# Attention and spectral filter on one core: another order of the attention's operations, and the wr product in three passes of rounded parts

## The chip, the cores and the metric

One NeuronCore of a Trainium2 chip runs the whole program. The metric is the device time of one execution in microseconds (us), the median of several executions. The engines are TensorE (PE; PEld is its weight load), VectorE (DVE), ScalarE (ACT), GpSimd (POOL) and SyncE (SP), which here only issues DMAs. Each engine works through its own list of instructions in order and waits on semaphores.

## What is computed

The input x has 8 images of 128 channels and 32 x 32 pixels. The first layer is self-attention with a residual:

```
hn  = groupnorm(x) * norm_w + norm_b             # 16 groups
q, k, v = conv1x1(hn; wq, bq), (wk, bk), (wv, bv)
att = softmax(q^T k * 128**-0.5)                 # 1024 x 1024, for each image
x1  = x + conv1x1(v att^T; wp, bp)
```

The second layer filters x1 in the frequency domain with a kernel that depends on the image:

```
xf     = fftshift(fft2(x1, ortho))
center = mean over channels of |xf|, the middle 7 x 7
params = relu(center @ w1 + b1) @ w2 + b2        # a small MLP
kern   = anisotropic 7 x 7 Gaussian of params
filt   = conv(xf, kern, zero padding)            # real and imaginary part
out    = ifft2(ifftshift(wr @ filt)).real + x1
```

The filter commutes with wr, so the kernel multiplies wr with x1 itself, scales the result by the kernel's response in pixel space, and subtracts the terms that the zero padding leaves out at the border.

## The kernel before

**Rounded parts.** Most products are made of fp32r operands: a value is split into a rounded high part and the rest (names in H and L), and three passes high x high, high x low and low x high are added up in PSUM (`passes`). High parts are copied by ACT, low parts subtracted by DVE or POOL. Products with small operands, and the product with wr, are made of plain fp32 operands in one matmul, which the profile shows as two instructions.

**Attention, images 0 to 7.** `attention` runs the function `image(b, cur, prev, nxt)` of every engine for image 0, in a loop for images 1 to 6, for image 7, and once more for what is left of image 7 (`last_image`). Three images are in work at once: b itself (`cur`), the end of image p = b - 1 (`prev`) and the start of image b + 1 (`nxt`). The order within `image` is written out by hand for each engine. An image has 8 tiles t of 128 rows. For each tile PE makes the scores (`scores`, 6 matmuls, in two alternating PSUM places), DVE their negative maxima (`row_max`, L1402), ACT the exponentials (`exp`, L1059) into one of two tiles of E. Then the tile has to be transposed. Tiles 2, 3, 6 and 7 are turned by PE (`transposes`, L610), ACT and DVE take their parts out (`et_hi` L1067, `et_lo` L1418). Tiles 0, 1, 4 and 5 (`MOVED`) take another way: DVE turns blocks of 32 x 32 (`turn_blocks`, L1431), SP sends the tile to DRAM (`send`, L453) and brings it back in another order as four DMAs (`fetch`, L459), ACT rounds it (`moved_hi`, L1073) and POOL makes the low part (`moved_lo`, L1801). In image 0 tiles 0 and 1, in image 7 tiles 4 and 5 are turned by PE too. Tiles 4 and 5 of an image are fetched while the next image runs. `values` multiplies the transposed tiles with v in two halves h of four steps c; `normalise` (L1452), `out_hi` (L1036) and `out_lo` (L1795) make the input of `out_project`; `residual` (L1461) adds x; `x1_transposes` (L662), `x1_hi`, `x1_lo` and `analysis` (L675) give the features R of the border terms and of the 7 x 7 centre. `group_norm_...`, `hn`, `hn_hi`, `hn_lo` and `project` prepare q and k of image b + 1. `tokens` (L448) loads the transposed image for v; `send_sums` (L466) and `fetch_sums` (L471) spread the sums of the softmax by way of DRAM.

Each wait stands in front of the instruction that needs it. `scores(t)` waits for `exp(t-2)`, since it writes to the same PSUM place. On ACT `moved_hi(b, 1)` stands ahead of `exp(b, 4)`, and `moved_hi(b, 4)`, `et_hi(b, 7, 1)` and `moved_hi(b, 5)` stand last in an image, the exponential of the next image's tile 0 behind them.

**The second layer.** In `last_image` and behind it PE runs the wr products of x1 (`mixed_x(n, h)`: 16 halves of 512 columns, two PSUM banks in turn, taken out by ACT into GX, L1107), those of the features (`mixed_r(n)`: 8 instructions an image, taken out by ACT into RT, L1112), `r3`, and the small matmuls of the MLP between them. DVE runs the MLP as a chain of some 35 operations on 49 x 8 elements (`params`, `mlp_kernel`, L1655 to L1732); one of its steps, a power, is done by POOL (L1871, it waits for `v_n2` from L1682 and releases L1690). The chain ends in L1725 (`v_ex`); ACT takes the exponential, PE the sum (`p_sum`), DVE divides (K), PE spreads K (`p_k3`), and the filter's tables (`column`, `corner`) follow. Then come `khat`, `v3`, `vt` and, for each image, the synthesis `z` (18 matmuls), to which DVE adds (`result`, L1500) what POOL has multiplied (`k_x1`, L1814) and accumulated by DMA (L1816). `g_full` (L1485) is a DVE product of two SBUF operands.

POOL's list behind the attention is: `out_lo(p, 0)`, `out_lo(p, 1)`, `keep_x1(p, 0)` (L1806), the load of SYH (L1824), `keep_x1(p, 1)`, the clearing of G3 (L1864), three loads (L1865 to L1867), the power (L1871), eight `k_x1`.

Of the kernel before, what the change touches and what calls it, by code (L numbers as in the profile page):

```python
# [200 lines left out]
def attention_filter_kernel(nc, x, norm_w, norm_b, wq, bq, wk, bk, wv, bv, wp, bp, w1, b1, w2, b2,  # L201
# [4 lines left out]
    with ExitStack() as ctx:  # L206
# [29 lines left out]
        WRT = sb("WRT", [P, P])  # L236
        VEC = sb("VEC", [P, 6])
# [122 lines left out]
        def late(name, shape, column):  # L360
# [7 lines left out]
        KHAT = (E[:, 2 * N:3 * N], E[:, 3 * N:4 * N])  # L368
        RT = late("RT", [P, B * 4 * P], A_ETL)
# [15 lines left out]
            p_k3 a_k3 v_k3 g_g3z p_g v_g a_g3  # L385
# [46 lines left out]
        def _(sp):  # L432
# [89 lines left out]
        def _(pe):  # L522
# [281 lines left out]
            def image(b, cur, prev, nxt):  # L804
# [23 lines left out]
                if cur and not moved(b, 1):  # L828
                    transposes(b, 1, 0)
                    transposes(b, 1, 1)  # L830
                if prev:
                    values(p, 1, 0)
                    values(p, 1, 1)
                    out_project(p, 0, True, nxt)
                    values(p, 1, 2)
                if cur:
                    transposes(b, 2, 0)
                if prev:
                    x1_transposes(p, 0)
                    values(p, 1, 3)  # L840
                if cur:
                    transposes(b, 2, 1)
                if prev:
# [7 lines left out]
                if not prev:  # L851
                    pe.wait_ge(s["d_mlp"], 16 * 4)
                    mm(bank(PV_BANK)[0:NF, W1S_AT:W1S_AT + HID],
                       MISC[0:NK, M_SEL:M_SEL + NF], W1[:], True, True).then_inc(s["p_w1s"], 1)
                if cur:
                    scores(b, 4)
                    transposes(b, 3, 0)
                    scores(b, 5)
                    transposes(b, 3, 1)
                if nxt:  # L860
                    group_norm_variance(b + 1, MISC_BANK)
                if cur and not moved(b, 4):
                    transposes(b, 4, 0)
                if cur:
                    scores(b, 6)
# [4 lines left out]
                if cur and not moved(b, 4):  # L870
                    transposes(b, 4, 1)
                if cur:
                    values(b, 0, 1)
                if cur and not moved(b, 5):
                    transposes(b, 5, 0)
                if prev:
                    out_project(p, 1, True, nxt)
                if cur and not moved(b, 5):
                    transposes(b, 5, 1)
                if cur:  # L880
                    scores(b, 7)
                    transposes(b, 6, 0)
                if prev:
                    x1_transposes(p, 1)
                if cur:
                    transposes(b, 6, 1)
                    values(b, 0, 2)
                if nxt:
                    project(b + 1, QI, 0, "p_q", 0)
                    project(b + 1, QI, 1, "p_q", 0)  # L890
                    project(b + 1, KI, 0, "p_k", N)
                if cur:
# [1008 lines left out]
```

## Time and profile before

| | us |
|---|---|
| median of 3 runs | 387.15 (387.1 to 388.23) |
| profiled execution, its own time | 387.33 |
| its span, first to last instruction | 385.3 |
| PE busy | 361.6 (94% of the span) |
| DVE busy | 282.4 (73%) |
| ACT busy | 239.0 (62%) |
| POOL busy | 171.0 (44%) |
| DMA | 56.59 MB, mean 147 GB/s |

Busy time is what the records of an engine cover. Matmuls are pipelined: a matmul's record is longer than the distance to the next one, so the distance between starts is what a matmul costs, and the span counts from the first to the last instruction, 2.03 us less than the execution's own time. The granted clock of PE is 0.999 of full speed over the span. A bracket at the end of a timeline row gives the idle time of the engine before the instruction and what ended it.

### The profile page before, as it was taken

The numbers are of one execution on the slowest core, as the hardware profiler recorded it, in microseconds if no ns is written. First come the engines' busy times: TensorE is split into PE (matmuls) and PEld (weight loads), VectorE is DVE, ScalarE is ACT, GpSimd is POOL, SyncE is SP. The second block draws the span as 40 slices with busy tenths as digits, with TensorE's granted clock in tenths as the row PEclk, the third lists the DMA queues.
The fourth block names the chain that finished last, engine by engine and source line by source line (L and its number), as shares of the span: only waits on it lengthen the run. The fifth ranks groups of instructions, "written<-read, shape, count | busy, mean of one in ns | idle before, by whom it ended". The sixth has DMA issues, their size and how long they took to land.

```text
span 385.3 us, 6464 instructions
## 1 busy us (share of the span) xinstructions
PE 361.6 (94%) x2013; PEld 293.2 (76%) x2013; DVE 282.4 (73%) x495; ACT 239.0 (62%) x418; POOL 171.0 (44%) x132
## 2 busy tenths in 40 slices
PE   4969979999999999999999999999989899989996
PEld 2548658787788778887877887788878675779995
DVE  3879868989797899779897978997677235116663
ACT  1476755794877578567848775785686265563440
POOL 1013253754665283637545652836360331075660
PEclk9999999999999999999999999999999999999999
DMA  4921957184536726471845367264701092037787
GB/s 117 338 97 17 337 179 211 54 216 160 119 130 171 209 68 181 144 192 54 244 135 114 131 170 212 72 178 141 194 28 55 3 270 52 2 70 173 196 219 219
DMA packets 32224, 56.59 MB, mean 147 GB/s; under 512 B 6416, under 2 KB 21520, under 8 KB 31984
## 3 DMA queue, kind: packets, MB, share of 16 engines
q1 hardware_dynamic: 28960, 46.60, 40.2%
q0 software_dynamic: 1952, 9.13, 10.3%
q10 hardware_dynamic: 1296, 0.66, 0.6%
q8 instruction: 9, 0.15, 0.1%
q14 instruction: 7, 0.06, 0.1%
HBM read 33.04 MB, written 19.14 MB: 135 GB/s over the span
## 4 chain that ended last, share of the span: by engine, by line
PE 56%; DMA 20%; SPq 7%; DVE 5%; ACT 5%; issue 5%; ACTq 1%; POOL 0%; DVEq 0%
PE PS L524 45%; DMA ETL<-away 10%; DMA away<-E 7%; SPq L459 6%; PE PS L675 6%; PE PS L610 4%; DMA X<-in_x 3%; DVE E L1431 3%; ACT E L1059 2%; DVE NMX L1402 1%; PE PS L662 1%; ACT ETH L1067 1%; DMA VEC<-in_L_conv_bp 1%; DVE ETL L1418 1%; SPq L444 1%
## 5 line engine op out<-in xcount | busy, mean ns | idle before, releaser
L1801 POOL TENSOR_TENSOR ETL<-ETL,ETH 128x1024 fp32r<-128x1024 f32 x28 | 66.8, 2397 | 62.9 <-ACT ETH L1073 62.9
L1059 ACT ACTIVATE E<-PS,NMX 128x1024 f32<-128x1024 f32 x64 | 71.2, 1114 | 26.5 <-DVE NMX L1402 26.0
L1402 DVE TENSOR_REDUCE NMX<-PS 128x1 f32<-128x1024 f32 x64 | 77.1, 1207 | 2.5 <-PE PS L524 0.9
L1418 DVE TENSOR_TENSOR ETL<-PS,ETH 128x512 fp32r<-128x512 f32 x72 | 49.1, 684 | 11.4 <-ACT ETH L1067 10.7
L524 PE MATMUL PS<-ETH,VH 128*128 128x512 f32 x128 | 52.2, 408 | 0.0
L524 PE MATMUL PS<-ETL,VH 128*128 128x512 f32 x128 | 51.0, 399 | 0.0
L524 PE MATMUL PS<-KH,QH 128*128 128x512 f32 x128 | 43.3, 419 | 7.9 <-ACT E L1059 7.0
L524 PE MATMUL PS<-ETH,VL 128*128 128x512 f32 x128 | 50.4, 394 | 0.0
L1067 ACT ACTIVATE ETH<-PS 128x512 fp32r<-128x512 f32 x72 | 42.4, 593 | 8.8 <-PE PS L610 8.5
L610 PE MATMUL PS<-MISC,E 128*128 128x128 f32 x288 | 43.2, 274 | 3.4 <-DVE ETL L1418 2.4
L610 PEld LDWEIGHTS PS<-MISC,E 128*128 128x128 f32 x288 | 34.1, 140 | 13.4 <-issue 5.5
L524 PE MATMUL PS<-KL,QH 128*128 128x512 f32 x128 | 40.1, 395 | 0.1
L524 PE MATMUL PS<-KH,QL 128*128 128x512 f32 x128 | 39.8, 392 | 0.0
L1073 ACT ACTIVATE ETH<-ETL 128x1024 fp32r<-128x1024 f32 x28 | 29.6, 1059 | 14.9 <-DMA ETL<-away 14.8
L1431 DVE STREAM_TRANSPOSE E<-E 128x1024 f32<-128x1024 f32 x28 | 34.6, 1236 | 1.9 <-PE PS L524 1.5
L1795 POOL TENSOR_TENSOR HNL<-T,HNH 128x512 fp32r<-128x512 f32 x16 | 20.6, 1291 | 33.7 <-ACT HNH L1036 33.6
L1787 POOL TENSOR_TENSOR VL<-XTF,VH 128x512 fp32r<-128x512 f32 x16 | 20.7, 1292 | 31.5 <-ACT VH L1031 31.5
L524 PEld LDWEIGHTS PS<-KH,QH 128*128 128x128 f32 x128 | 20.7, 189 | 13.8 <-ACT E L1059 10.4
L1814 POOL TENSOR_TENSOR GX<-GX,E 128x1024 f32<-128x1024 f32 x8 | 19.4, 2419 | 24.5 <-ACT E L1101 24.5
L524 PEld LDWEIGHTS PS<-ETH,VH 128*128 128x128 f32 x128 | 24.1, 188 | 6.5 <-issue 1.3
L524 PEld LDWEIGHTS PS<-KL,QH 128*128 128x128 f32 x128 | 23.9, 188 | 6.3 <-DVE KL L1396 1.0
L524 PEld LDWEIGHTS PS<-KH,QL 128*128 128x128 f32 x128 | 24.0, 188 | 5.5
(192 smaller groups left out, 752.0 us busy)
## 6 DMA issues: line engine op xcount, KB each, us to landing
away<-E SPq DMA_DIRECT2D x28, 512.0 KB, 2.9
ETL<-away SPq DMA_DIRECT2D x112, 128.0 KB, 4.0
XTF<-in_xt SPq DMA_DIRECT2D x8, 512.0 KB, 4.9
RB<-sums SPq DMA_DIRECT2D x16, 256.0 KB, 4.5
GX<-X POOLq DMA_DIRECT2D x8, 512.0 KB, 4.6
X<-in_x SPq DMA_DIRECT2D x7, 512.0 KB, 7.8
out<-X SPq DMA_DIRECT2D x7, 512.0 KB, 4.3
ETH<-in_synh POOLq DMA_DIRECT2D x1, 1024.0 KB, 5.2
```

What stands on the lines that cost most here:

```text
L459: sp.dma_start(raw_tile(t)[32 * g:32 * g + 32, :] .rearrange("p (a n) -> p a n", a=4), away[MOVED.index(t)][:, :, g].rearrange("a j n -> j ...
L524: return pe.matmul(o, a, b_, start=start, stop=stop)
L610: ins = pe.transpose(bank(ET_BANK + k)[:, j * P:(j + 1) * P], e_tile(t)[:, c0:c0 + P], eye)
L675: ins = pe.matmul(out_, a, r.rearrange("c (k n) -> c k n", k=2), start=j == 0 and n == 0, stop=j == 3 and n == 2, skip_group_check=True)
L1059: act.activation(e_tile(t), s_bank(t), ACT.Exp, bias=NMX[:, t % 2:t % 2 + 1], accum_out=RS[:, t:t + 1]).then_inc(s["a_exp"], 1)
L1067: act.activation(et[:, h, 4 * k:4 * k + 4, i * P:(i + 1) * P], bank(ET_BANK + k).rearrange("p (j n) -> p j n", j=4), ACT.Copy).then_inc(s[ ...
L1073: act.activation(eth_rows(t), raw_rows(t), ACT.Copy).then_inc(s["a_hp"], 1)
L1402: dve.tensor_reduce(NMX[:, t % 2:t % 2 + 1], s_bank(t), AX.X, ALU.max, negate=True)\
L1418: TT(etl_rows(h)[:, 4 * i:4 * i + 4, j_].rearrange("p s j n -> p j s n"), bank(ET_BANK + k).rearrange("p (j s n) -> p j s n", j=4, n=32), ...
L1431: dve.transpose(block_tile(t).rearrange("p (g j n) -> p j g n", g=4, j=TILES), e_tile(t).rearrange("p (j g n) -> p j g n", g=4, j=TILES))\
L1787: TT(VL[:, 4 * k:4 * k + 4, :], xt_half(k), VH[:, 4 * k:4 * k + 4, :].bitcast(F32), ALU.subtract).then_inc(s["g_vl"], 1)
L1801: TT(low, raw_rows(t), eth_rows(t).bitcast(F32), ALU.subtract)\
```

## The change

Two things change. **The order** of operations in `image` is another one on all five engines; the operations themselves stay. In the loop (all of `cur`, `prev` and `nxt`; s = scores, v = values, T = transposes, b without an index) PE's order is

```
before: s0 s1 v(p,0,3) s2 s3 v(p,1,0) v(p,1,1) out(p,0) v(p,1,2) T2.0 x1T(p,0)
        v(p,1,3) T2.1 gn s4 T3.0 s5 T3.1 gnvar s6 v(0,0) v(0,1) out(p,1) s7
        T6.0 x1T(p,1) T6.1 v(0,2) Q0 Q1 K0 T7.0 K1 analysis0 T7.1 analysis1
after:  s0 s1 v(p,0,3) s2 s3 v(p,1,0) v(p,1,1) out(p,0) v(p,1,2) T2.0 x1T(p,0)
        T2.1 s4 gn T3.0 v(p,1,3) s5 T3.1 gnvar s6 out(p,1) s7 v(0,0) x1T(p,1)
        T6.0 v(0,1) v(0,2) T6.1 Q0 T7.0 analysis0 Q1 K0 K1 T7.1 analysis1
```

On ACT `moved_hi(b, 1)` moves behind `exp(4)` and `out_hi(p, 1)`, `value_hi(b, 0)` behind the two `et_hi` of tile 2, and `moved_hi(b, 4)` behind `high_half` and `et_hi(7, 1)`; `moved_hi(p, 5)` is now written as the first instruction of the next image. On DVE `turn_blocks(4)` moves ahead of `et_lo(3, 1)`, `residual(p, 1)` ahead of `group_norm_c`, `normalise(p, 1)` behind `row_max(4)`. On SP the two sends of tiles 4 and 5 are written at the start of the next image, and `send_sums(p, 0)` and `tokens(b)` stand between the fetch of tile 4 and the fetch of tile 5; `fetch_sums(p, 1)` stands ahead of the sends of tiles 0 and 1. On POOL `keep_x1(p, 0)` moves ahead of `hn_lo`, `keep_x1(p, 1)` ahead of `moved_lo(b, 4)`.

**The wr product of x1** is made of rounded parts: ACT writes the high part (`split_hi`, 16 activations), POOL the low part (`split_lo`, 16 subtractions), and `mixed_x` becomes three fp32r passes. wr itself is split once, in image 0. One `mixed_r` stands earlier: `mixed_r(3)` moves ahead of the wait for `a_ex`, and each later one moves up by one place. The diff, cut to its core (PE's order in `image` is the list above):

```diff
@@ -476,31 +488,29 @@
...
                 if prev and moved(p, 4):
+                    send(p, 4)
+                if prev and moved(p, 5):
+                    send(p, 5)
+                if prev and moved(p, 4):
                     fetch(p, 4)
+                if prev:
+                    send_sums(p, 0)
+                if cur and prev:
+                    tokens(b)
                 if prev and moved(p, 5):
                     fetch(p, 5)
                 if prev:
                     fetch_sums(p, 0)
-                if cur and prev:
-                    tokens(b)
-                if prev:
                     send_sums(p, 1)
+                    fetch_sums(p, 1)
                 if cur and moved(b, 0):
                     send(b, 0)
                 if cur and moved(b, 1):
                     send(b, 1)
-                if prev:
-                    fetch_sums(p, 1)
                 if cur and moved(b, 0):
                     fetch(b, 0)
                 if cur and moved(b, 1):
                     fetch(b, 1)
-                if cur:
-                    send_sums(b, 0)
-                if cur and moved(b, 4):
-                    send(b, 4)
-                if cur and moved(b, 5):
-                    send(b, 5)
...
@@ -690,12 +700,15 @@
             def mixed_x(n, h):
 
                 if n == 0:
+                    pe.wait_ge(s["g_wr"], 1)
                     pe.wait_ge(s["a_exp"], TILES * B)
                 else:
                     pe.wait_ge(s["a_gx"], 2 * n + h - 1)
                 pe.wait_ge(s["g_x1"], 2 * n + h + 2)
-                mm(bank(2 + h), WRT[:], X[:, n * N + h * HALF:n * N + (h + 1) * HALF], True, True)\
-                    .then_inc(s["p_gx"], 1)
+                pe.wait_ge(s["g_xs"], 2 * n + h + 1)
+                for m, (a, r) in enumerate(passes(WRH[:], WRL[:], mix_hi(n, h), mix_lo(n, h))):
+                    ins = mm(bank(2 + h), a, r, m == 0, m == 2)
+                ins.then_inc(s["p_gx"], 1)
 
@@ -932,10 +949,11 @@
             r3(2)
             mixed_x(5, 0)
             mixed_x(5, 1)
+            mixed_r(3)
             pe.wait_ge(s["a_ex"], 1)
             mm(A[0:NK, 64:64 + B], MISC[0:NK, M_ONES:M_ONES + NK], ML[:, ML_K, :], True, True)\
                 .then_inc(s["p_sum"], 1)
-            mixed_r(3)
+            mixed_r(4)
             pe.wait_ge(s["v_k"], 1)
             for g, w in enumerate((M_SEL, M_SELT)):
                 ins = mm(A[0:K_ROWS, K3_AT + g * B:K3_AT + (g + 1) * B],
@@ -1101,7 +1119,21 @@
                 act.activation(KHAT[n % 2][:, h * HALF:(h + 1) * HALF], bank(2 + h), ACT.Copy)\
                     .then_inc(s["a_kh2"], 1)
 
+            def split_hi(n):
+                for h in range(2):
+                    if n < 4:
+                        act.wait_ge(s["p_s"], TILES * B)
+                    elif n < 6:
+                        act.wait_ge(s["p_pv"], 2 * B)
+                    else:
+                        act.wait_ge(s["p_tr"], 2 * turn(B - 1, TILES - 1) + 2)
+                    act.wait_ge(s["g_x1"], 2 * n + h + 2)
+                    act.activation(mix_hi(n, h), X[:, n * N + h * HALF:n * N + (h + 1) * HALF],
+                                   ACT.Copy).then_inc(s["a_xs"], 1)
+
             def mixed_x(n):
+                if n + 2 < B - 1:
+                    split_hi(n + 2)
                 for h in range(2):
                     act.wait_ge(s["p_gx"], 2 * n + h + 1)
                     act.activation(GX[:, n * N + h * HALF:n * N + (h + 1) * HALF], bank(2 + h),
@@ -1142,9 +1174,11 @@
...
                 act.wait_ge(s["a_ur"], 1)
                 act.activation(UNUSED[:], ONE[:], ACT.Sqrt).then_inc(s["a_root"], 1)
+                split_hi(0)
                 out_hi(p, 0)
                 x1_hi(p, 0)
                 out_hi(p, 1)
+                split_hi(1)
                 mixed_x(0)
...
@@ -1180,60 +1215,58 @@
...
                 if cur and moved(b, 0):
                     moved_hi(b, 0)
                 if cur:
-                    et_hi(b, 2, 1)
+                    et_hi(b, 3, 0)
+                    exp(b, 4)
+                if prev:
+                    out_hi(p, 1)
                 if cur and moved(b, 1):
                     moved_hi(b, 1)
                 if cur:
-                    et_hi(b, 3, 0)
-                    exp(b, 4)
                     et_hi(b, 3, 1)
-                if prev:
-                    out_hi(p, 1)
+                    exp(b, 5)
...
                     project_hi(KH, N, 1, VEC[:, 3:4], "p_k", "a_kh", b + 1)
+                if prev:
+                    high_half(p, bank(MISC_BANK))
+                if cur:
+                    et_hi(b, 7, 1)
                 if cur and moved(b, 4):
                     moved_hi(b, 4)
-                if prev:
-                    high_half(p, bank(MISC_BANK))
-                if cur:
-                    et_hi(b, 7, 1)
-                if cur and moved(b, 5):
-                    moved_hi(b, 5)
...
@@ -1806,6 +1840,14 @@
                 pool.tensor_copy(lines(X[:, bass.ds(p * N + h * HALF, HALF)]), blocks(h))\
                     .then_inc(s["g_x1"], 1)
 
+            def split_lo(n, h):
+
+                pool.wait_ge(s["a_xs"], 2 * n + h + 1)
+                if n >= 2:
+                    pool.wait_ge(s["p_gx"], 2 * n + h - 3)
+                TT(mix_lo(n, h), X[:, n * N + h * HALF:n * N + (h + 1) * HALF],
+                   mix_hi(n, h).bitcast(F32), ALU.subtract).then_inc(s["g_xs"], 1)
+
...
@@ -1817,8 +1859,12 @@
                     .then_inc(d_kxx[n], 16)
 
             def last_image(p):
+                split_lo(0, 0)
+                split_lo(0, 1)
                 out_lo(p, 0)
                 out_lo(p, 1)
+                split_lo(1, 0)
+                split_lo(1, 1)
                 keep_x1(p, 0)
                 pool.wait_ge(s["p_pv"], 2 * B - 1)
@@ -1848,28 +1897,39 @@
...
+            for h in range(2):
+                split_lo(2, h)
...
+            for n in (3, 4):
+                for h in range(2):
+                    split_lo(n, h)
+            split_lo(5, 0)
             pool.wait_ge(s["g_one"], 3)
             pool.wait_ge(s["v_n2"], 1)
             TT(ML[:, ML_NR, :], ML[:, ML_N2, :], PLUS_HALF[0:NK, :].broadcast_to([NK, B]),
                ALU.pow).then_inc(s["g_nr"], 1)
+
+            split_lo(5, 1)
+            for n in (6, 7):
+                for h in range(2):
+                    split_lo(n, h)
...
```

## Rows read from the trace of the kernel before

**Rows 1.** Busy time by stretch, one round of the attention's loop (`x` counts instructions)

```profile
105.19:140.34 35.15, 34.74 (x184) 28.69 (x185) 30.57 (x51) 24.86 (x42) 18.71 (x14) 1.00 0.52 150
```

**Rows 2.** Timeline of PE, one round of the loop (start us, us, engine, line)

```profile
120.63 0.63 PE L524 MATMUL PS<-KH,QH 128*128 128x512 f32 x2
...
122.03 0.62 PE L524 MATMUL PS<-KH,QH 128*128 128x512 f32 x2
...
140.34 0.73 PE L524 MATMUL PS<-KH,QH 128*128 128x512 f32 x2 [0.41 <-ACT E L1059]
```

**Rows 3.** Timeline of ACT, the same round

```profile
120.81 1.06 ACT L1073 ACTIVATE ETH<-ETL 128x1024 fp32r<-128x1024 f32 x1 [0.42 <-DMA ETL<-away]
123.60 1.12 ACT L1059 ACTIVATE E<-PS,NMX 128x1024 f32<-128x1024 f32 x1 [1.74 <-DVE NMX L1402]
...
139.10 1.10 ACT L1059 ACTIVATE E<-PS,NMX 128x1024 f32<-128x1024 f32 x1
```

**Rows 4.** DMA issues of the token loads (KB each, median us to landing)

```profile
XTF<-in_xt SPq DMA_DIRECT2D x8, 512.0 KB, 4.9
```

**Rows 5.** Timeline of PE, image 7

```profile
281.20 0.66 PE L610 MATMUL PS<-MISC,E 128*128 128x128 f32 x4 [0.97 <-ACT E L1059]
```

**Rows 6.** Timeline of PE, one image's wr product of x1 and what follows

```profile
321.41 1.88 PE L524 MATMUL PS<-X,WRT 128*128 128x512 f32 x4
323.13 0.61 PE L524 MATMUL PS<-RT,SYF 112*128 112x128 f32 x4
```

**Rows 7.** Groups by line: ACT's rounding of 512 columns from SBUF (busy us, mean ns)

```profile
L1031 ACT ACTIVATE VH<-XTF 128x512 fp32r<-128x512 f32 x16 | 10.2, 638 | 22.1 <-PE PS L524 22.1
```

**Rows 8.** Timeline of ACT, POOL and PE behind the attention

```profile
296.62 0.20 ACT L1144 ACTIVATE CONST<-CONST 128x1 f32<-128x1 f32 x1
...
298.86 1.29 POOL L1795 TENSOR_TENSOR HNL<-T,HNH 128x512 fp32r<-128x512 f32 x1 [9.12 <-ACT HNH L1036]
...
300.25 0.45 PE L524 MATMUL PS<-HNH,WH 128*128 128x512 f32 x1
...
305.93 1.26 POOL L1795 TENSOR_TENSOR HNL<-T,HNH 128x512 fp32r<-128x512 f32 x1 [5.79 <-ACT HNH L1036]
...
309.19 0.61 POOL L1806 COPY X<-T 128x512 f32<-128x512 f32 x1 [0.90 <-DVE T L1461]
...
311.67 0.51 POOL L1867 DMA_DIRECT2D ETH<-in_gam  x1
...
320.71 1.68 POOL L1871 TENSOR_TENSOR ML<-ML,CONST 49x8 f32<-49x8 f32 x1 [8.53 <-DVE ML L1682]
```

**Rows 9.** DVE's product L1485, all eight: duration ns min/median/max, first and last start

```profile
L1485 DVE TENSOR_TENSOR GF<-GC,MISC x8: 618/1321/1899, 331.8 to 373.5; 112x448 f32<-112x448 f32 x8
```

**Rows 10.** Timeline of POOL and DVE around one of these products

```profile
357.46 2.39 POOL L1814 TENSOR_TENSOR GX<-GX,E 128x1024 f32<-128x1024 f32 x1 [2.60 <-ACT E L1101]
...
359.01 1.32 DVE L1485 TENSOR_TENSOR GF<-GC,MISC 112x448 f32<-112x448 f32 x1
```

**Rows 11.** Timeline of DVE, the MLP's chain

```profile
318.89 0.17 DVE L1664 SCALAR_TENSOR_TENSOR ML<-ML 49x16 f32<-49x16 f32 x1
...
322.42 0.16 DVE L1690 TENSOR_TENSOR ML<-ML 49x8 f32<-49x8 f32 x1 [1.44 <-POOL ML L1871]
...
323.48 0.16 DVE L1701 TENSOR_TENSOR ML<-ML 49x8 f32<-49x8 f32 x1
...
325.30 0.16 DVE L1725 TENSOR_TENSOR ML<-ML 49x8 f32<-49x8 f32 x1
```

**Rows 12.** Timeline of PE behind the MLP

```profile
328.50 1.13 PE L524 MATMUL PS<-K,ETH 96*112 96x16 f32 x7
...
336.21 1.04 PE L524 MATMUL PS<-WRT,R 128*112 128x128 f32 x8
...
338.39 0.71 PE L524 MATMUL PS<-RT,SYF 112*128 112x128 f32 x4 [0.92 <-ACT RT L1112]
...
342.75 0.71 PE L524 MATMUL PS<-RT,SYF 112*128 112x128 f32 x4 [0.99 <-ACT RT L1112]
```

More of the change, by code:

```diff
@@ L834, in image @@
                     out_project(p, 0, True, nxt)
+                if cur and not moved(b, 1):
+                    transposes(b, 1, 0)
+                if prev:
                     values(p, 1, 2)
+                if cur and not moved(b, 1):
+                    transposes(b, 1, 1)
                 if cur:
@@ L861, in image @@
                     group_norm_variance(b + 1, MISC_BANK)
+                if cur:
+                    scores(b, 6)
                 if cur and not moved(b, 4):
                     transposes(b, 4, 0)
+                if prev:
+                    out_project(p, 1, True, nxt)
+                if cur and not moved(b, 4):
+                    transposes(b, 4, 1)
                 if cur:
-                    scores(b, 6)
+                    scores(b, 7)
+                if cur and not moved(b, 5):
+                    transposes(b, 5, 0)
                 if not prev:
@@ L976, in _ @@
             khat(0, 1)
-            mixed_r(4)
+            mixed_r(5)
             v3(0)
@@ L982, in _ @@
             khat(1, 1)
-            mixed_r(5)
+            mixed_r(6)
             for i in range(B):
@@ L1165, in image @@
                     act.activation(WH[:, 2:3, :], WT[:, 2:3, :], ACT.Copy).then_inc(s["a_wh"], 1)
+                    act.activation(WRH[:], WRT[:], ACT.Copy).then_inc(s["a_wh"], 1)
+                if prev and moved(p, 5):
+                    moved_hi(p, 5)
                 if cur:
@@ L1182, in image @@
                     exp(b, 3)
+                    et_hi(b, 2, 0)
                 if prev:
@@ L1205, in image @@
                     et_hi(b, 4, 1)
+                if cur and not moved(b, 5):
+                    et_hi(b, 5, 0)
                 if cur:
@@ L1208, in image @@
                 if cur and not moved(b, 5):
-                    et_hi(b, 5, 0)
+                    et_hi(b, 5, 1)
                 if nxt:
                     hn_hi(b + 1, prev)
-                if cur and not moved(b, 5):
-                    et_hi(b, 5, 1)
-                if cur:
-                    et_hi(b, 6, 0)
                 if prev:
@@ L1218, in image @@
                 if cur:
+                    et_hi(b, 6, 0)
                     exp(b, 7)
@@ L1227, in image @@
                 if nxt:
+                    project_hi(QH, 0, 1, BQS[:, 0:1], "p_q", "a_qh", b + 1)
+                    project_hi(KH, N, 0, VEC[:, 3:4], "p_k", "a_kh", b + 1)
                     project_hi(KH, N, 1, VEC[:, 3:4], "p_k", "a_kh", b + 1)
-                if cur and moved(b, 4):
-                    moved_hi(b, 4)
                 if prev:
@@ L1234, in image @@
                     et_hi(b, 7, 1)
-                if cur and moved(b, 5):
-                    moved_hi(b, 5)
+                if cur and moved(b, 4):
+                    moved_hi(b, 4)
             attention(image, act)
@@ L1265, in _ @@
             k_hi(0)
+            mixed_r(4)
             mixed_x(6)
@@ L1272, in _ @@
             k_hi(1)
-            mixed_r(4)
+            mixed_r(5)
             v3_copy(0)
@@ L1279, in _ @@
             k_hi(2)
-            mixed_r(5)
+            mixed_r(6)
             for i in range(B):
@@ L1575, in image @@
                     row_max(b, 5)
-                    et_lo(b, 3, 1)
-                    keep_scale(b)
-                if cur and not moved(b, 4):
-                    et_lo(b, 4, 0)
                 if nxt:
@@ L1584, in image @@
                 if cur:
+                    et_lo(b, 3, 1)
                     row_max(b, 6)
+                if cur and not moved(b, 4):
+                    et_lo(b, 4, 0)
+                    et_lo(b, 4, 1)
+                if prev:
+                    residual(p, 1)
                 if nxt:
                     group_norm_c(b + 1)
-                if cur and not moved(b, 4):
-                    et_lo(b, 4, 1)
                 if cur and not moved(b, 5):
@@ L1593, in image @@
                     hn(b + 1)
-                if prev:
-                    residual(p, 1)
+                if cur and moved(b, 5):
+                    turn_blocks(b, 5)
                 if cur and not moved(b, 5):
                     et_lo(b, 5, 1)
-                if cur and moved(b, 5):
-                    turn_blocks(b, 5)
                 if cur:
```

101 lines of the change are left out of this document (51 added, 50 removed).

## The prediction

> **What bounds the kernel now.** I read the busy time by stretch first: one round of the attention's loop takes 35.15 us, in which PE is busy 34.74, DVE 30.57, ACT 24.86 and POOL 18.71 [rows 1]. PE is the bound there, and 0.41 us of a round are idle. PE's timeline tells where: all of it stands ahead of the scores of tile 6, which wait for ACT's exponential [rows 2]. That is `exp(4)`; it starts at 139.10 [rows 3], behind `moved_hi(1)`, which ACT had to do first. An instruction that follows a wait is also slow to start: the two matmuls at 140.34 are recorded with 0.73 us, those at 120.63 with 0.63 [rows 2]. What can be won in a round is so the 0.41 us and about 0.1 us for each wait that goes.
>
> At the seam of two rounds ACT's timeline shows the other late landing: `moved_hi(5)` waits 0.42 us for its DMA and ends at 121.87; the exponential behind it then waits 1.74 us longer, for DVE [rows 3]. So a landing there may come 1.7 us later before PE feels it.
>
> Behind the attention PE is the bound again, but its order is mixed with the MLP's chain on DVE, POOL's one power in its middle, and at the end `column` at 328.50, after which the tables, `khat` and `z` follow almost without idle time, but for 0.92 and 0.99 us in which `r3` waits for a copy of ACT [rows 12]. POOL has little to do there: its power starts at 320.71 after 8.53 us of idling [rows 8]. This is the stretch in which the change puts 16 subtractions on POOL.
>
> **The change, part by part.**
>
> *Order in the loop (6 rounds).* `exp(4)` now stands ahead of `moved_hi(1)`, so `scores(6)` no longer waits for tile 1's landing: -0.41 us and one restart, -0.1. New is `scores(7)` right behind `scores(6)` and `out_project(p, 1)`: it needs `exp(5)`, which follows `row_max(5)`, `moved_hi(1)` and `et_hi(3, 1)`; I charge one short wait, +0.1. Sum -0.4 a round, -2.4 in all. Bounds: at best 0.9 a round (the idle time and five restarts, an estimate from [rows 2]). At worst a loss: SP now sends the token load ahead of the fetch of tile 5, so the fetch lands later by something between nothing and that load's whole 4.9 us from issue to landing [rows 4]; beyond the 1.7 us of slack PE stops at `scores(2)`, which waits for `exp(0)` behind `moved_hi(5)`. So 0 to 3.2 us a round. I take 0: the load and the fetch share the DMA engines only for the load's data, and `turn_blocks(5)` and the sends come earlier with the shorter round. The other moved DMAs: `send_sums(p, 0)` and both `fetch_sums` go out later, behind fetches; `normalise`, which waits for them, stands behind two maxima and a block turn of the next round, so they are costed at nothing.
>
> *Image 0 to 1.* `exp(0)` of image 1 still stands behind both `moved_hi`, and DVE's maxima come sooner; the token load delays tile 5 here too. Nothing, with 1 us either way. *Image 7.* PE's turn of tile 4 waits 0.97 us for `exp(4)` [rows 5]; that goes, other waits come closer: -0.7 (0 to -1).
>
> *Three passes for one fp32 product.* Four instructions of one image take 1.72 us (321.41 to 323.13) [rows 6], a half 0.86. Six fp32r matmuls take 1.40 us (120.63 to 122.03) [rows 2], so three take 0.70. PE saves 0.16 x 16 = 2.6 us.
>
> *What pays for it.* ACT does 16 activations of 0.64 us [rows 7], 10 us in a stretch where it has room. POOL does 16 subtractions of 1.29 us, 20.6 us in all (`out_lo` at 298.86 is the same form) [rows 8], and they stand in its list ahead of things that others wait for. Step by step:
>
> 1. ACT is free at 296.8 [rows 8]; the first high part is there at 297.4, and POOL's `split_lo(0, ...)` run to 300.0. `out_lo(p, 0)` starts then and not at 298.86. PE stood at `out_project(p, 0)` at 300.25, right behind the old end of `out_lo` at 300.15 [rows 8]: it now waits 1.15 us, and the chain to `out_lo(p, 1)` shifts with it, whose end moves from 307.19 to 308.35.
> 2. From there to the end of the loads POOL had 312.18 - 307.19 - 0.90 idle = 4.1 us of work [rows 8]. With four subtractions in between, 5.2, it is done at 317.65. Five more, 6.45 us, stand ahead of the power: not before 324.1, against 320.71.
> 3. DVE's steps of the MLP have, most of them, two operands in SBUF (six from L1664 to L1682, fourteen from L1690 to L1725). Such an operation does not run beside POOL's tensor operations: the product L1485 takes 618 ns when POOL is idle and 1321 in the median [rows 9], and the row at 359.01 ends at 360.33, 0.48 us after POOL's operation at 359.85 [rows 10]; it had to wait until POOL was done. No row shows such a small operation beside POOL, so its wait lies between nothing and the rest of a subtraction. I take the latter, since the row is of the same engines and the same operands.
> 4. Then the chain advances by one or two operations for each subtraction. Of the six ahead of the power three run between POOL's subtractions 3, 4 and 5, each putting POOL back by its own 0.15 us, and the rest behind the last, at 324.6, about 0.2 us apart: the power runs from 325.2 to 326.9, 4.5 us later than before (322.39).
> 5. POOL starts the last five subtractions at once. DVE gets L1690 through behind the first, L1692 and L1693 behind the second, L1695 and L1696 behind the third, L1698 behind the fourth, and L1701 behind the fifth, at 326.9 + 6.45 + 5 x 0.15 = 334.1. From L1701 to the end of L1725 it needs 325.46 - 323.48 = 2.0 us as before [rows 11]: `v_ex` at 336.1 instead of 325.46, 10.6 later.
> 6. From `v_ex` to `column` it was 328.50 - 325.46 = 3.0 us; so `column` starts at about 339.1. PE has two halves of `mixed_x` and `mixed_r(3)` for this time and then stands still. The 1.6 us that the passes save up to there are swallowed by the wait.
> 7. Behind `column` it gains: one `mixed_r` less (1.04 [rows 12] less its drain, 0.9), three halves (0.5), and the waits of 0.92 and 0.99, since those copies are now made a place earlier: -3.3.
>
> Tail: 10.6 - 3.3 = +7.3. By no waiting at all in step 3, the power would end at 325.8, 3.4 later, and the tail would be +0.2; that is the other end.
>
> The Trainium skill (SBUF — State Buffer, "Who interferes with whom") says that a VectorE instruction with two SBUF inputs and a GpSimd instruction that reads SBUF exclude each other through a shared port, for the whole instruction. By that rule the size of the operation does not matter, and the sum is the +7.3; the trace agrees for the large product, and no row shows it for the small ones.
>
> **Sum.** -2.4 - 0.7 + 0 + 7.3 = +4.2 on the profiled execution's 387.33: 391.5. That execution is 0.2 above the median of the runs, so 391.3.
>
> **The rivals.**
>
> *The small operations don't wait* (the port decides only for long ones): tail +0.2, total 387.3 - 2.4 - 0.7 + 0.2 - 0.2 = 384.2, faster. For it: no row shows a small one waiting. Against it: [rows 9, 10]. It decides at the point where `column` starts: the gains are 3.1 + 3.3, so with `column` before 334.9 the change is faster. Chance 0.22.
>
> *The order brings all it can*, 0.9 x 6, 1.0 in image 7 and 1.0 at image 1, with the tail as forecast: 387.1 - 7.4 + 7.3 = 387.0, no change. For it: PE has work at each place where it waited. Against: DVE's 30.57 us of a round of 35.15 leave it little room [rows 1]. Chance 0.11.
>
> *Tile 5 lands too late*: the token load costs its whole 4.9 us less 1.7 in one round of two, about 1.6 a round, or 9.6, in place of -2.4. With half of the tail's cost it is 387.1 + 9.6 - 0.7 + 3.7 = 399.7, with less of a delay some 394. Chance 0.10.
>
> *The forecast* has 0.57; its own range is 388.5 to 394.5 (the attention between -5 and 0, the tail between 6 and 9, if DVE gets no turn at all between POOL's subtractions).
>
> **How the numbers follow.** 391.3 is the likeliest case. A measurement of this kernel can tell 0.3%, 1.2 us, from no change. Slower: nearly all of the forecast (0.52) and the late landing (0.10), 0.62. Faster: most of the first rival (0.19) and some of the second (0.05), 0.24. The same: 0.14. The range runs from 383.5, just below the first rival, to 394.5; a late landing in every round or a better attention on top of a free chain lie outside.
>
> **What would show it.** Step 1: `out_lo(p, 0)` 1.1 us later against `out_hi(p, 0)`, and PE's wait for it. Steps 2 and 4: POOL's power behind nine subtractions, near 325. Steps 3 and 5: operations such as L1690, L1692 or L1698 recorded with about 1 us instead of 0.16, each ending with a subtraction. Step 6: PE idle some 6 us ahead of `p_sum`. Step 7: no wait ahead of `r3`. In the loop: rounds of about 34.75 us and no wait at `scores(6)`. If the small operations keep 0.16 us beside POOL, step 3 is wrong and the time near 384; if `moved_hi(5)` ends more than 3 us into a round and `scores(2)` waits, the landing is at fault.

## The result, and the profile after

The changed kernel takes 404.86 us (median of five runs, 403.76 to 408.15) against 388.23 us before: 1.043 times, 95% interval 1.0387 to 1.0473. The forecast was slower by 4.2 us; it is slower by 16.6. The profiled execution took 408.15 us with a span of 406.3; it is the longest of the five, so its times lie a little above the median's. Where some executions of a kernel are longer than the rest at a lower clock, the ratio and its interval are of the others alone, while a median given beside them is of all.

The page's part with the busy time and the span in 40 slices, of the changed kernel:

```profile
PE 373.4 (92%) x2029; PEld 307.9 (76%) x2029; DVE 294.7 (73%) x495; ACT 245.5 (60%) x435; POOL 191.4 (47%) x149
...
PE   5879959998998999999999999989997975999996
...
PEclk9989979999999999999999999999999985569999
```

The row to look at is PEclk. But for a dip to 7 tenths in slice 6, it stands at or near full speed until slice 32, then falls to 8, 5, 5 and 6 tenths; in PE's row PE is busy at 9 tenths for part of that. Four columns of a span of 406.3 us are 41 us. The windows of the loop and of the tail (columns: stretch, its length, busy time of PE, PEld, DVE, ACT and POOL, granted clock, DMA share, GB/s):

```profile
95.80:131.58 35.78, 34.63 (x185) 28.48 (x185) 30.73 (x50) 24.67 (x42) 18.80 (x14) 1.00 0.52 150
131.58:166.67 35.09, 34.61 (x185) 28.47 (x185) 30.71 (x50) 24.68 (x42) 18.82 (x14) 1.00 0.50 148
...
324.00:341.30 17.30, 9.55 (x46) 7.49 (x45) 15.52 (x37) 9.10 (x22) 12.44 (x10) 0.73 0.38 89
341.30:349.50 8.20, 8.19 (x36) 7.29 (x36) 0.59 (x4) 2.16 (x5) 0.00 (x0) 0.50 0.00 0
349.50:362.50 13.00, 13.00 (x81) 11.94 (x81) 1.64 (x4) 4.46 (x10) 2.93 (x2) 0.50 0.01 1
```

Two things answer to [rows 1]. These two rounds take 35.78 and 35.09 us, and the five from 95.80 to 272.12 us 35.26 on average, not 34.75, so the loop brought nothing. And from 341.3 to 362.5 PE works without a pause at 0.50 of its clock, the lower of its two levels, 1.2 GHz; in the kernel before, the same work ran at 1.00.

**The loop.** ACT's timeline and PE's, at the seam ahead of the first of these rounds, to be held against [rows 3] and [rows 2]:

```profile
93.60 1.06 ACT L1091 ACTIVATE ETH<-ETL 128x1024 fp32r<-128x1024 f32 x1 [2.29 <-DMA ETL<-away]
94.56 1.10 ACT L1077 ACTIVATE E<-PS,NMX 128x1024 f32<-128x1024 f32 x1
```

```profile
95.80 0.73 PE L534 MATMUL PS<-KH,QH 128*128 128x512 f32 x2 [1.27 <-ACT E L1077]
```

The wait at `scores(6)` is gone as forecast, but `moved_hi(5)` now waits 2.29 us for its landing in place of 0.42, the exponential follows it without a gap where it waited 1.74 us for DVE before, and PE stands still for 1.27 us ahead of `scores(2)`. At image 1 the same wait is 4.69 us, and there the clock falls as well (the dip in slice 6):

```profile
55.00:60.00 5.00, 2.25 (x5) 1.82 (x6) 2.08 (x3) 3.41 (x6) 2.37 (x1) 0.55 0.17 59
60.00:65.00 5.00, 5.00 (x18) 3.97 (x17) 4.55 (x6) 1.87 (x4) 1.28 (x1) 0.77 0.78 269
65.00:70.00 5.00, 5.00 (x29) 4.25 (x29) 2.29 (x6) 2.67 (x6) 0.00 (x0) 1.00 0.55 154
```

**The tail.** POOL's timeline, then DVE's steps of the MLP, then PE's waits:

```profile
302.40 2.55 POOL L1848 TENSOR_TENSOR XSL<-X,XSH 128x512 fp32r<-128x512 f32 x2 [9.99 <-ACT XSH L1131]
304.89 1.28 POOL L1829 TENSOR_TENSOR HNL<-T,HNH 128x512 fp32r<-128x512 f32 x1
...
322.40 6.24 POOL L1848 TENSOR_TENSOR XSL<-X,XSH 128x512 fp32r<-128x512 f32 x5
329.93 1.68 POOL L1926 TENSOR_TENSOR ML<-ML,CONST 49x8 f32<-49x8 f32 x1 [1.29 <-DVE ML L1716]
331.59 6.14 POOL L1848 TENSOR_TENSOR XSL<-X,XSH 128x512 fp32r<-128x512 f32 x5
```

```profile
324.63 1.57 DVE L1698 SCALAR_TENSOR_TENSOR ML<-ML 49x16 f32<-49x16 f32 x1
326.24 1.18 DVE L1701 TENSOR_TENSOR ML<-ML 49x8 f32<-49x8 f32 x1
327.45 1.21 DVE L1704 TENSOR_SCALAR ML<-ML 49x8 f32<-49x8 f32 x1
328.58 0.15 DVE L1705 TENSOR_SCALAR ML<-ML 49x8 f32<-49x8 f32 x1
...
331.63 4.90 DVE L1724 TENSOR_TENSOR ML<-ML 49x8 f32<-49x8 f32 x1 [0.31 <-POOL ML L1926]
336.57 1.18 DVE L1726 TENSOR_TENSOR ML<-ML 49x8 f32<-49x8 f32 x1
```

```profile
306.23 0.50 PE L534 MATMUL PS<-HNH,WH 128*128 128x512 f32 x1 [0.79 <-POOL HNL L1829]
...
332.98 0.76 PE L534 MATMUL PS<-XSH,WRH 128*128 128x512 f32 x1 [2.31 <-POOL XSL L1848]
...
340.73 0.33 PE L534 MATMUL PS<-ML,MISC 49*49 49x8 f32 x2 [4.43 <-ACT ML L1293]
```

The operations of 0.16 us in [rows 11] take 1.2 to 1.6 us while POOL subtracts, 0.15 again where the fifth subtraction has ended (328.58), and one takes 4.90 us, over four subtractions in a row. From the power's end to that of `v_ex` it is 8.83 us (331.61 to 340.44) in place of 3.07. PE waits 2.31 us for the subtraction that POOL does behind the power, then 4.43 for the end of the chain, and comes out of the waits with half its clock: it is at 0.50 already from 332 to 334 us, behind the first of them.

### The profile page after: what moved, and what is told of

Read it like the earlier page. It is cut to its first block, busy times and chain, and to the rows that moved or that the text cites. A ratio compares the mean times of both kernels' runs of the same rounds, so it can differ in the third digit from the quotient of the medians.

```text
span 406.3 us, 6565 instructions
## 1 busy us (share of the span) xinstructions
PE 373.4 (92%) x2029; PEld 307.9 (76%) x2029; DVE 294.7 (73%) x495; ACT 245.5 (60%) x435; POOL 191.4 (47%) x149
## 4 chain that ended last, share of the span: by engine, by line
PE 70%; DVE 9%; DMA 8%; issue 4%; SPq 3%; ACT 2%; POOL 2%; ACTq 1%; DVEq 0%; POOLq 0%
PE PS L534 58%; PE PS L620 6%; PE PS L685 4%; DMA ETL<-away 3%; DVE NMX L1437 3%; DMA X<-in_x 2%; DMA away<-E 2%; PE PS L672 2%; ACT E L1077 1%; DVE ML L1724 1%; SPq L471 1%; DVE ETL L1453 1%; DMA VEC<-in_L_conv_bp 1%; SPq L456 1%; DVE E L1466 1%
## 5 line engine op out<-in xcount | busy, mean ns | idle before, releaser
L534 PE MATMUL PS<-KH,QH 128*128 128x512 f32 x128 | 44.8, 432 | 11.9 <-ACT E L1077 10.9
L620 PEld LDWEIGHTS PS<-MISC,E 128*128 128x128 f32 x288 | 35.1, 145 | 9.9 <-issue 4.5
L534 PE MATMUL PS<-KL,QH 128*128 128x512 f32 x128 | 41.1, 403 | 0.0
```

What stands on the lines that cost most here:

```text
L534: return pe.matmul(o, a, b_, start=start, stop=stop)
L620: ins = pe.transpose(bank(ET_BANK + k)[:, j * P:(j + 1) * P], e_tile(t)[:, c0:c0 + P], eye)
```

## The experiments

Ratios are to the kernel before, run on the same chip beside them (medians of 388.65 to 389.61 us). Four parts of the tail are compared by the lengths between the starts of four rows of each trace: DVE's first operation on the MLP's outputs, DVE's first behind `p_sum`, DVE's copy of the G columns (right behind the columns), and PE's last matmul:

| kernel | outputs to sum | sum to copy | copy to end | granted clock behind the sum |
|---|---|---|---|---|
| before | 8.15 | 4.71 | 50.62 | 1.00 |
| changed | 16.99 | 8.32 | 53.39 | 0.50 up to 362 us |
| wr product alone | 16.97 | 8.31 | 52.62 | 0.50 up to 358 us |
| no subtractions of images 2 to 7 | 8.62 | 4.75 | 47.39 | 1.00 |
| six fillings more | 16.07 | 6.10 | 47.39 | 1.00 |
| before, power 4 us later | 11.71 | 8.78 | 55.62 | 0.50 up to 352 us |
| before, power 10 us later | 17.85 | 8.89 | 55.62 | 0.50 up to 357 us |

### Which half of the change

One kernel keeps the attention's new order and takes the wr product, with its order behind the attention, from before; the other does the reverse.

> The attention's new order with the wr product, its subtractions and the order behind the attention as they were before. Theory A (the order by itself loses: exp(0) of image 1 stands behind a tile 5 that lands later, the seam waits of 1.27, 1.15, 0.48 and 0.22 us take back what scores(6) won, and the clock is low from about 54 to 62 us): 392 to 394, with PE idle over 4 us ahead of the first exponential of image 1. Theory B (the order is worth the 3.1 us of the forecast, and what the changed kernel loses there comes from the wr product's new work in image 0): 385.

> The wr product in three passes with the attention's order of before. Theory A (DVE's small steps are shut out by POOL's subtractions, and PE, left waiting, then runs at half its clock): 398 to 401, +10 to +13, with the granted clock near 0.50 for some 20 us or more ahead of and behind column. Theory B (shut out, but no fall of the clock without the later start): 395, the +7.3 of the forecast.

The order alone: 390.3 us, ratio 1.0006 (0.9958 to 1.0054). It was neither of the two: no gain or loss clear of noise. The wr product alone: 404.03 us, 1.0379 (1.0301 to 1.0458), theory A with its fall of the clock, and some 3 us above its time. So nearly all of the loss is the wr product's, and the 3.1 us forecast for the order are missing.

### POOL's subtractions

```
-            for n in (3, 4):
-                for h in range(2):
-                    split_lo(n, h)
-            split_lo(5, 0)
```

and likewise those of images 2, 5, 6 and 7.

> The changed kernel without POOL's twelve subtractions of images 2 to 7; their passes read the low parts of images 0 and 1 again. PE's passes and ACT's rounded copies stay. Theory A (POOL's subtractions hold DVE, DVE holds PE, the idle PE loses its clock): all of it goes, 387 to 391, clock 1.00 behind 302 us, small operations of DVE at 0.16 us again. Theory B (ACT's sixteen copies and the three passes hold PE as well): 396 or more, and DVE's chain is free but PE waits for ACT.

388.74 us, ratio 0.9966 (0.9924 to 1.0008): theory A. The same DVE steps without them:

```profile
323.83 0.17 DVE L1698 SCALAR_TENSOR_TENSOR ML<-ML 49x16 f32<-49x16 f32 x1
...
324.22 0.16 DVE L1704 TENSOR_SCALAR ML<-ML 49x8 f32<-49x8 f32 x1
...
327.36 0.16 DVE L1724 TENSOR_TENSOR ML<-ML 49x8 f32<-49x8 f32 x1 [1.44 <-POOL ML L1920]
```

Twelve instructions of POOL, and PE's waits for what they write, carry the loss behind the MLP's outputs: from there to the end it takes 60.76 us without them, 78.70 with them and 63.48 before. ACT's copies and PE's passes carry none of it. The next kernel only moves four of them:

```
             split_lo(5, 1)
+            pool.wait_ge(s["v_ex"], 1)
             for n in (6, 7):
```

> The changed kernel with POOL waiting for v_ex before the four subtractions of images 6 and 7, so that behind the power only one subtraction stands beside DVE's chain. Theory A (the subtractions shut DVE out): the 4.90 us operation behind the power shrinks to about 1.3, v_ex comes 4 us earlier, the time falls by 4 to 400 or 401, and by up to 12 if PE's clock then stays up. Theory B (DVE's chain is late for the power's late start alone): 404 to 406, PE waiting for the held low parts in addition.

The 4.90 us operation takes 1.23, and `v_ex` comes 4.2 us behind the power in place of 8.8: shut out, as theory A has it. Its four runs lie far apart, 389.87, 391.03, 400.52 and 404.91 us, with mean granted clocks of 0.987, 0.989, 0.966 and 0.958. In the profiled one (391.03) PE still waits 2.31 us for the subtraction behind the power, but no longer ahead of `p_sum`; the clock is 0.55 from 330.0 to 333.6 us and 1.00 from there. The two long runs have no trace; their lower mean clocks would fit a fall that lasted, but that is not shown.

### The half clock by itself

Two kernels give PE something to do in its waits, old fp32 products whose result is overwritten:

```
+                if 2 * n + h < 12:
+                    mm(bank(2 + h), WRT[:], X[:, n * N + h * HALF:n * N + (h + 1) * HALF], True, True)
                 pe.wait_ge(s["g_xs"], 2 * n + h + 1)
```

> The changed kernel with the old fp32 product of each half (0.86 us) put in ahead of the wait for its low part, for images 0 to 5: PE has work where it stood still, its result is overwritten. Theory A (the half clock, not the wait alone, is 8 to 10 us of the loss): the granted clock stays at 1.00 from 319 us on, or falls for a shorter time, and the time falls to 396 to 400 although PE does 10 us more. Theory B (the clock costs little, the chain sets the end): 405 to 412.

406.54 us, 1.0443 (1.0369 to 1.0517): theory A missed, and the time lies where theory B had it. It does not decide between them, as PE still stood still for 2.42 us ahead of `p_sum`, and its clock was 0.50 from 342 to 358 us. With six fillings more, ahead of the three waits that were left:

> The run with old products ahead of the waits for the low parts, with six more of them (0.86 us each): four ahead of PE's wait for a_ex, one ahead of that for v_k, one ahead of that for v_k3. Theory A (the half clock costs about 9 us, and it comes from PE standing still ahead of p_sum): the clock stays at 1.00 behind 300 us, the step from the first sum of the MLP to the copy of the G columns takes 4.7 to 6 us in place of 8.3, the rest to the end 47.4 in place of 53; 396 to 398 in all, faster than the changed kernel although PE does 15 us more. Theory B (the clock falls whatever PE does there, or the filling costs what it brings): 403 to 408.

401.74 us, 1.0339 (1.0283 to 1.0395). The clock stayed up:

```profile
327.60:343.70 16.10, 15.91 (x65) 10.03 (x66) 13.59 (x36) 9.47 (x22) 10.95 (x9) 1.00 0.19 40
343.70:350.00 6.30, 6.30 (x45) 4.75 (x46) 0.88 (x6) 2.05 (x5) 0.00 (x0) 1.00 0.00 0
350.00:360.00 10.00, 10.00 (x100) 9.17 (x99) 2.19 (x5) 6.52 (x17) 3.68 (x3) 1.00 0.01 2
```

Behind the sum it is 8.2 us shorter than the changed kernel (53.49 against 61.71), though PE does more there; the fillings cost 3.1 us between the first wr product and the MLP's outputs (16.96 against 13.83), so that the total stays above theory A. The reverse is cleaner: the kernel before, untouched but for memsets ahead of POOL's power, which make the chain late. (Two DVE steps beside them are held too, but in the run with four they end at 323.86, well before the power at 327.63.)

```
+            pool.wait_ge(s["g_g3z"], 1)
+            for i in range(4):
+                pool.memset(G3[:], 0.0).then_inc(s["g_idle"], 1)
+                pool.wait_ge(s["g_idle"], i + 1)
             TT(ML[:, ML_NR, :], ...
```

> The kernel before, with ten memsets of 128x1024 (0.94 us each by the trace) ahead of POOL's power, behind its wait for DVE: nothing but a chain that is 9.5 us late. Theory A (a PE left idle so long loses its clock for some 20 us beyond): 388 + 9.5 + 7 to 9 = 404 to 407, clock 0.50 across the columns and corners. Theory B (late is late, and no more): 397 to 398.

> The same with four memsets, 3.8 us. Theory A with the fall only behind a long stillness: 388 + 3.8 = 392, clock 1.00, as PE's idle stretches of up to 2 us in the other runs left it up. Theory A with the fall from a short one too: 399 to 401. Theory B: 392.

Ten memsets: 410.03 us, 1.0567 (1.0507 to 1.0628). Four: 402.09 us, 1.0364 (1.0303 to 1.0424). Both by theory A, 3 and 1 us above it, the short one by the form in which a short wait is enough. PE's row and the windows of the run with four:

```profile
331.00 0.25 PE L524 MATMUL PS<-ML,MISC 49*49 49x8 f32 x2 [4.33 <-ACT ML L1259]
```

```profile
324.00:331.00 7.00, 2.67 (x11) 1.12 (x9) 2.69 (x19) 2.44 (x6) 3.48 (x3) 1.00 0.00 0
331.00:336.00 5.00, 5.00 (x19) 3.64 (x19) 0.69 (x4) 1.19 (x4) 0.00 (x0) 0.53 0.01 3
336.00:340.00 4.00, 4.00 (x17) 2.94 (x17) 0.00 (x0) 1.09 (x2) 0.00 (x0) 0.50 0.00 0
340.00:352.00 12.00, 11.96 (x70) 9.12 (x69) 1.72 (x4) 3.85 (x8) 1.24 (x1) 0.51 0.00 0
```

A wait of 4.33 us is paid once as itself and then again: the two steps behind it take 4.07 and 5.00 us longer, 9.1 in all (8.78 - 4.71 and 55.62 - 50.62), and with a wait of 10.39 us hardly more, 9.2. At this place the price is that of the fall and does not grow with the wait. It is not the same everywhere: behind the wait of 4.69 us at image 1 of the changed kernel the clock is at 1.00 again from 65 us, 7 us behind the wait's end at 57.75, and in the run below that moves the subtractions, behind a wait of 4.23 us that ends at 320.26, from 330:

```profile
320.00:323.00 3.00, 2.74 (x26) 2.48 (x27) 0.37 (x2) 2.97 (x6) 0.91 (x1) 0.65 1.15 246
323.00:326.00 3.00, 3.00 (x15) 2.48 (x14) 1.16 (x8) 1.70 (x5) 0.00 (x0) 0.50 0.65 141
326.00:330.00 4.00, 4.00 (x22) 3.45 (x20) 2.95 (x18) 3.04 (x7) 2.97 (x3) 0.78 0.00 0
330.00:335.00 5.00, 4.41 (x31) 3.75 (x30) 2.62 (x14) 2.98 (x7) 3.32 (x4) 1.00 0.39 108
```

What decides how long the half clock lasts, these runs do not show.

### The token load

The first kernel is the new order alone with one load moved; the second has `exp(b, 0)` ahead of `moved_hi(p, 5)` in its place.

```
-                if cur and prev:
-                    tokens(b)
                 if prev and moved(p, 5):
                     fetch(p, 5)
+                if cur and prev:
+                    tokens(b)
```

> The attention's new order alone (the wr product as before), but with the token load behind the fetch of tile 5 again. Theory A (the load ahead of the fetch makes tile 5 land some 3 us later, moved_hi(5) then stands ahead of exp(0), and this eats what the order wins): ACT's waits for tile 5 at the seams fall from 1.3 to 2.7 us to under 1, PE's waits ahead of scores(2) go, 386 to 387.5, below the order alone. Theory B (the seam is limited by DVE's maxima, not by the landing): no difference from the order alone, 389 to 390.

> The attention's new order alone, with exp(0) of an image ahead of moved_hi(5) of the image before it on ACT. Theory A (the late landing holds exp(0)): PE's waits of 0.6 to 1.8 us ahead of scores(2) go, and the wait of 4.4 us at image 1 shrinks to 3 or less; 386 to 388, unless the products of tile 5 wait in their place. Theory B: 389 to 390.

The load behind the fetch: 380.13 us, ratio 0.9779 (0.9743 to 0.9816), better than its own theory. The exponential ahead: 387.54 us, 0.9956 (0.9926 to 0.9986), a part of it; PE then waits 0.37 to 0.39 us at every seam. ACT at a seam of the first, and three of its rounds:

```profile
187.90 1.06 ACT L1087 ACTIVATE ETH<-ETL 128x1024 fp32r<-128x1024 f32 x1 [0.51 <-DMA ETL<-away]
189.26 1.12 ACT L1073 ACTIVATE E<-PS,NMX 128x1024 f32<-128x1024 f32 x1 [0.30 <-DVE NMX L1426]
```

```profile
87.00:121.55 34.55, 34.55 (x185) 28.42 (x185) 30.75 (x50) 24.78 (x42) 18.71 (x14) 1.00 0.49 150
121.55:156.10 34.55, 34.55 (x185) 28.42 (x186) 30.74 (x50) 24.74 (x42) 18.75 (x14) 1.00 0.51 154
156.10:190.65 34.55, 34.55 (x185) 28.45 (x186) 30.72 (x50) 24.88 (x42) 18.72 (x14) 1.00 0.49 150
```

PE is busy for the whole of each round, which takes 0.6 us less than before; no idle time is left in it. At image 1 it waits 1.61 us in place of 4.69 in the changed kernel. The slack of this seam is the second row's 0.30 us; at others of the run the same wait for DVE is up to 0.93. Whether the price belongs to the load or to the new order, and whether it is paid in the changed kernel too, two more runs tell: the changed kernel with the load moved back, and the kernel before with the load moved ahead.

> The changed kernel with nothing but the token load moved behind the fetch of tile 5. Theory A (the load's place costs 9 us here too, beside what the subtractions cost): 394 to 397, the tail unchanged with its half clock. Theory B (the tail's chain swallows it, or the seams have another cause beside the wr product's work): 400 to 405.

> The kernel before with nothing but the token load moved ahead of the fetch of tile 5. Theory A (the load delays tile 5 by some 3 us, beyond the slack of 1.7 us): 1 to 2 us a round, 397 to 402. Theory B (the old order has the slack for it): 388 to 391.

The changed kernel with the load behind the fetch: 398.84 us, 1.0233 (1.0189 to 1.0278), 6 us less than with it ahead, a little short of theory A. The kernel before with the load ahead: 398.22 us, 1.0234 (1.0196 to 1.0273), 9.6 more than before: theory A. `moved_hi(5)` at a seam there:

```profile
92.70 1.06 ACT L1073 ACTIVATE ETH<-ETL 128x1024 fp32r<-128x1024 f32 x1 [3.62 <-DMA ETL<-away]
```

### What could be had

Four kernels look for a better version: `mixed_r` a place earlier in the kernel before and nothing else; the subtractions where POOL idles (0 and 1 between the two `out_lo`, 2 to 5 ahead of the power with more room for low parts, 6 and 7 behind `v_ex`); the new order with the load behind the fetch and `mixed_r` together; and, to see what three passes could bring at best, the changed kernel with the load behind the fetch and without the subtractions of images 2 to 7.

> The kernel before with one thing of the change alone: mixed_r(3) ahead of p_sum and each later mixed_r a place earlier. Theory A (the two waits of r3 for ACT's copy, 0.92 and 0.99 us, go and nothing takes their place): 1.5 to 2 us below before. Theory B (another wait takes their place): no difference.

> The wr product in three passes with the attention's order of before, and the subtractions where POOL idles and DVE's chain is not under way: images 0 and 1 between out_lo(p,0) and out_lo(p,1), images 2 to 5 ahead of the power with room for their low parts in two more places of SBUF, images 6 and 7 behind v_ex; the memset and one load of a table go behind the power. Theory A (where the subtractions stand decides, not that they are there): PE waits for POOL no more than before, the clock stays up, 385 to 387. Theory B (those ahead of the power still hold the steps that lead to it by 1 to 3 us): 389 to 392, and up to 402 where the clock falls with PE's stillness.

> The attention's new order with the token load behind the fetch, the wr product in fp32 as before, and mixed_r one place earlier. If the two gains add (380.1 for the first, some 2 to 3 for the second): 377 to 378.5, faster than both kernels. If they don't: 380.

> The changed kernel with the token load behind the fetch and without POOL's subtractions of images 2 to 7 (their passes read the low parts of images 0 and 1 again): what three passes could bring at best. Theory A (PE has time ahead of p_sum, so only the three halves behind column count, 0.5 us, and images 0 and 1 still hold out_project): 377 to 379, no better than the fp32 product in the same order. Theory B (all 2.6 us of PE count): 375 to 376.

`mixed_r` alone: 386.19 us, 0.9934 (0.9901 to 0.9967), by theory A; from the MLP's outputs to the end it takes 61.24 us against 63.48. The subtractions in other places: 393.41 us, 1.0119 (1.0081 to 1.0157), a little above theory B, and with another victim. It is now DVE's product over R ahead of the MLP that is shut out (0.57 us in the kernel before), and PE then waits 4.23 us for what follows from it:

```profile
314.58 3.88 DVE L1668 TENSOR_TENSOR R<-R 128x400 f32<-128x400 f32 x1
```

Order, load and `mixed_r` together: 381.8 us, 0.9784 (0.9739 to 0.9829), faster than both kernels, but no faster than without `mixed_r`, whose median in an earlier series was 380.13; that the gains add is not shown. With three passes and no subtractions of images 2 to 7: 378.52 us, 0.974 (0.9697 to 0.9783). From the MLP's outputs to the end it takes 60.77 us against 61.25 with the fp32 product, the 0.5 us of theory A.

## Why the prediction was wrong in its size

**The direction and the shut-out were right.** Step 1's wait of 1.15 us came as 0.79. By steps 3 to 6 `v_ex` was to end 9.2 us behind the power, and it took 8.83. Step 3 took the full wait as the likelier value, and the run without the subtractions shows that it was. It was a little off in its details: in step 5 DVE got one or two operations through behind each subtraction, while in the trace one operation found no turn for four of them; and `TENSOR_SCALAR` operations with a single SBUF operand were held as well (L1704, 1.21 us against 0.16), which the step had left out. The Trainium skill (SBUF — State Buffer, "Who interferes with whom") says that tensor_scalar can enter a mode that takes the shared ports, and that the loser of the lock waits for the whole instruction. The trace agrees on the first (L1704 ends with the fifth subtraction); on the second the measurement goes further, as L1724 waited over four instructions. Step 7, -3.3, is -3.2 in the run without the subtractions (47.39 against 50.62).

**Step 6 failed by leaving out the clock.** It let PE stand still and counted the stillness once. (The 2.31 us for the low part behind the power stood in no step, either.) What follows it was taken at the durations of before; it ran at 1.2 GHz for some 20 us. That is 8.8 us in the wr product alone (8.31 - 4.75 and 52.62 - 47.39, against the run without subtractions) and 9.1 in the kernel before with nothing but a late power. The tail is so about +1.0 for step 1 (from the last image's first analysis product to the first wr product it takes 12.8 us with the early subtractions alone, 11.7 in the new order without any), +8.8 for the chain (16.97 - 8.15), -3.2, and +8.8 for the clock: 15.4, where the wr product alone measured 15.2.

**"I take 0" for the token load failed.** The bounds had it, 0 to 3.2 us a round, and the rival "tile 5 lands too late" priced it at 9.6 us; the load ahead of the fetch in the old order cost 9.6. That the two numbers meet is luck: the rival had 1.6 us in each of six rounds, while in that run `scores(2)` of image 2 is 5.2 us later than before (94.90 against 89.71) and the five rounds behind it lose 0.7 each. I gave that rival 0.10 because of 1.7 us of slack read from the order of before. But the new order brings DVE's maxima sooner and leaves 0.30 us at the tightest seam of the run with the load behind, so that a landing 1.8 us later shows: against the `moved_hi(4)` ahead of it, `moved_hi(5)` starts 3.37 us later in the changed kernel (90.23 to 93.60) and 1.60 in the one with the load behind (186.30 to 187.90). "Image 0 to 1: nothing" fell to the same cause, 4.69 us of waiting against 1.72 in the changed kernel with the load behind, and this is the larger part: between these two traces `scores(2)` is 8.6 us apart at image 2 (95.80 and 87.19) and 12.1 at image 7 (272.12 and 259.98), so that the five rounds between lose 0.7 each. The 8.6 hold the longer wait, the slower clock behind it, and some 2 us from image 0, where the load has not moved. Without the load the order is worth more than forecast: 0.6 us a round where I had 0.4.

**Three passes** were to save 2.6 us on PE. Nearly all of it lies ahead of `p_sum`, where PE waits for the chain anyway; the last run leaves 0.5.

What stays open: why the changed kernel with the load moved back gains 6 us by the medians and not 9. The two profiled executions are 12.1 us apart (396.04 and 408.15), twice what the medians are, so the executions of one kernel differ by more than the 3 us that are missing. Open too is why two of the four runs that hold back the subtractions of images 6 and 7 took some 10 us longer, and what decides how long the clock stays down.

## What to carry to other kernels

Slack read from the old order is no slack in a new one that brings the other side sooner: recompute which arrival is last before a transfer is put in front of another in a queue. An idle stretch of TensorE has two prices, its own length and the slower clock behind it, and the second can be the larger: here 9 us behind the sum, for a wait of 4 us as for one of 10, while behind a wait as long at image 1 the clock was back in 7 us. A faster form of a product is worth nothing where its engine waits, and the preparation that it needs falls on engines whose chain sets that wait.

## What the runs showed of the hardware that was not expected

A run of POOL subtractions without gaps gave DVE no turn at all: 4.90 us for an operation of 0.16. In the run with four memsets, which only write, two `TENSOR_SCALAR` operations of DVE beside them took 1.01 and 0.97 us instead of 0.16. A `RECIPROCAL` that began 0.08 us behind a subtraction kept its 0.20 us in the first run with fillings, while the `TENSOR_TENSOR` behind it took 1.02. And with PE still for 4.33 us the granted clock was 0.50 for some 20 us of uninterrupted work behind it.
